# A gated cross-attention and expert block: the end of attention reordered, gates carried by the rows, a two-addition combination

## What was changed

The gates travel with the rows: a row has 132 floats, of which two are the first weight and the second weight less the first. `weigh` writes them into `rows_all`, and `scatter` also waits for them (`f_weighed`). In the routed stage `row_gate` picks the weight of each row (an expert that isn't the row's first takes the difference on top) and one more VectorE instruction multiplies `yb` by it. The combination becomes two additions of a whole group on VectorE (`combine`); ScalarE's and GpSimd's parts of it are gone, and `wtok` too. `shared_out` of groups 5 to 7 is one instruction; the bias is added earlier (`shared_bias`, in routed tiles 1 to 3).

The routing of a batch takes three steps instead of seven. The steps end at s = 31, and the drain is written out by hand on each engine, with the shared work of groups 0 and 1 spread in it. Scatters lag 15 steps instead of 17, one more stands in step 31, and the rest isn't paced by `h_done` any more. On PE, `keep_warm` adds dummy products with the identity at the start: 12, 8, twice 4, and 14.

```diff
-ROW = D + 2
+ROW = D + 4
-        LAST_STEP = TILES + 3
-        SCATTER_LAG = 17
+        LAST = TILES - 1
+        SCATTER_LAG = 15
         ROUTE_LAG = 11
-        RANKS_AT = 4
+        RANKS_AT = 2
         def steps(step):
-            for s in range(-5, LAST_STEP + 1):
+            for s in range(-5, TILES):
                 step(s)
...
+                    sp.wait_ge(r_gate, n - 3)
...
-                if b is not None and at == 2:
+                if b is not None and at == 1:
                     second_exponentials(b)
...
             steps(step)
 
+            hi_part(0)
+            row_features(LAST - 2)
+            hi_part(1)
+            probabilities(0, LAST)
+            probabilities(1, LAST)
+            sc.preload_act_table_set("silu_and_others")
+            outputs(0, LAST)
+            outputs(1, LAST)
+            shared_silu(0)
+            row_features(LAST - 1)
             hi_part(2)
+            row_features(LAST)
             expert_exponentials(NB - 1)
...
-            for g in range(GROUPS):
-                sc.wait_ge(o_in[g], 16)
-                for j in range(GT):
-                    t = GT * g + j
-                    nc.scalar.activation(y_in[g][:, j, 1, :], y_in[g][:, j, 1, :], ACT.Copy, scale=wtok[:, t, 1:2]).then_inc(o_w, 1)
...
             def scatter(t):
                 if has(t):
                     gp_.wait_ge(f_slot, t // BT + 1)
+                    gp_.wait_ge(f_weighed, 2 * (t // BT + 1))
...
+                if s == LAST:
+                    scatter(LAST + 1 - SCATTER_LAG)
                 normalise_rows(s - 1)
             steps(step)
-            rest = range(LAST_STEP - SCATTER_LAG + 1, TILES)
-            for i, t in enumerate(rest):
-                g, odd = divmod(i, 2)
-                if odd == 0 and g >= 1:
-                    gp_.wait_ge(h_done, CH * min(g, EARLY))
+            after_steps = TILES + 1 - SCATTER_LAG
+            output_bias(LAST - 1)
+            second_rstd(LAST - 2)
+            scatter(after_steps)
+            normalise_rows(LAST)
+            output_bias(LAST)
+            scatter(after_steps + 1)
+            second_rstd(LAST - 1)
+            scatter(after_steps + 2)
+            second_rstd(LAST)
+            for t in range(after_steps + 3, TILES):
                 scatter(t)
...
-            for g in range(GROUPS):
-                gp_.wait_ge(o_a, GT * g + GT)
-                gp_.wait_ge(o_w, GT * g + GT)
-                nc.gpsimd.tensor_tensor(x_res[:, GT * g:GT * g + GT, :], x_res[...], y_in[g][:, :, 1, :], ALU.add).then_inc(o_b, 1)
...
             def weigh(b):
                 after(nc.vector.reciprocal(den, den))
-                after(nc.vector.tensor_scalar(wtok[:, tiles, 0], den, tg[:, 1:2], None, ALU.mult))
-                after(nc.vector.tensor_tensor(wtok[:, tiles, 1], wtok[:, tiles, 0], e1, ALU.mult))
+                first, more = rows_all[:, tiles, D + 2], rows_all[:, tiles, D + 3]
+                nc.vector.tensor_scalar(first, den, tg[:, 1:2], None, ALU.mult).then_inc(f_weighed, 1)
+                after(nc.vector.tensor_scalar(e1, e1, 1.0, None, ALU.subtract))
+                ve.wait_ge(f_weighed, 2 * b + 1)
+                nc.vector.tensor_tensor(more, first, e1, ALU.mult).then_inc(f_weighed, 1)
...
                 if at == 0:
                     less_highest(b)
+                    first_choice(b)
                 if at == 1:
-                    first_choice(b)
-                if at == 2:
                     highest_of_rest(b)
-                if at == 3:
                     second_choice(b)
                 if at == RANKS_AT:
                     place(b)
-                if at == 5:
                     denominators(b)
-                if at == 6:
                     weigh(b)
...
+            normalise(LAST - 2)
+            row_sums(LAST)
+            row_inverses(LAST)
+            lo_part(0)
+            keep_logits(LAST - 3)
+            residual(LAST - 1)
+            second_statistics(LAST - 1)
+            lo_part(1)
             nc.vector.tensor_scalar(tg01[:, :], ...)
             nc.vector.tensor_scalar(tgbs2[:, :], ...)
+            normalise(LAST - 1)
+            residual(LAST)
+            second_statistics(LAST)
+            keep_logits(LAST - 2)
+            normalise(LAST)
+            keep_logits(LAST - 1)
+            keep_logits(LAST)
...
+                if g >= EARLY:
+                    ve.wait_ge(x_biased, g - EARLY + 1)
+                    nc.vector.scalar_tensor_tensor(xg, result_bank(g)[:, :], tg01[:, 0:1], xg, ALU.mult, ALU.add).then_inc(f_x2, 1)
+                    return
...
+            def shared_bias(g):
+                xg = x_res[:, GT * g:GT * g + GT, :]
+                nc.vector.tensor_tensor(xg, xg, tgbs2[...], ALU.add).then_inc(x_biased, 1)
...
             second_choice(NB - 1)
+            lo_part(2)
+            take_ranks(NB - 1)
+            place(NB - 1)
             denominators(NB - 1)
             weigh(NB - 1)
-            take_ranks(NB - 1)
-            place(NB - 1)
...
+            def row_gate(n):
+                nc.vector.scalar_tensor_tensor(xs_w[:, b4, :], xs_in[:, b4, :, D + 1], sched[:, 3, n:n + 1], xs_in[:, b4, :, D + 3],
+                                               ALU.not_equal, ALU.mult).then_inc(r_second, 1)
+                ve.wait_ge(r_second, n + 1)
+                nc.vector.tensor_tensor(xs_w[:, b4, :], xs_w[:, b4, :], xs_in[:, b4, :, D + 2], ALU.add).then_inc(r_gate, 1)
...
+                if 1 <= n <= GROUPS - EARLY:
+                    shared_bias(EARLY + n - 1)
                 row_index(n)
+                row_gate(n)
                 ve.wait_ge(r_y, n + 1)
-                nc.vector.tensor_tensor(yb[:, b4, :, :], ps[4 + n % 2][...], b2_all[...], ALU.add).then_inc(r_yb, 1)
+                nc.vector.tensor_tensor(yb[:, b4, :, :], ps[4 + n % 2][...], b2_all[...], ALU.add).then_inc(r_yraw, 1)
+                ve.wait_ge(r_yraw, n + 1)
+                ve.wait_ge(r_gate, n + 1)
+                nc.vector.tensor_tensor(yb[:, b4, :, :], yb[:, b4, :, :], xs_w[...], ALU.mult).then_inc(r_yb, 1)
...
-            def first_expert(g):
+            def combine(g):
                 ve.wait_ge(o_in[g], 16)
-                for j in range(GT):
-                    t = GT * g + j
-                    nc.vector.scalar_tensor_tensor(x_res[:, t, :], y_in[g][:, j, 0, :], wtok[:, t, 0:1], x_res[:, t, :], ALU.mult, ALU.add).then_inc(o_a, 1)
+                xg = x_res[:, GT * g:GT * g + GT, :]
+                nc.vector.tensor_tensor(xg, xg, y_in[g][:, :, 0, :], ALU.add).then_inc(o_a, 1)
+                ve.wait_ge(o_a, g + 1)
+                nc.vector.tensor_tensor(xg, xg, y_in[g][:, :, 1, :], ALU.add).then_inc(o_b, 1)
...
+            def keep_warm(n):
+                for _ in range(n):
+                    nc.tensor.matmul(ps[7][:, 0:P], ident[:, :], ident[:, :], start=True, stop=True)
             pe.wait_ge(ident_ready, 1)
+            keep_warm(12)
             pe.wait_ge(centre_ready, 1)
             pe.wait_ge(w_in[0], 16)
...
+            keep_warm(8)
...
                 attend(s - 1)
+                if s in (-2, -1):
+                    keep_warm(4)
                 project_qk(0, 1, s + 2)
...
                 project_v(1, s + 1)
+                if s == -2:
+                    keep_warm(14)
                 project_qk(0, 0, s + 3)
-                if s == TILES:
-                    transpose_tokens(2)
-                if s == TILES + 1:
-                    shared_hidden(1)
             steps(step)
+            transpose_tokens(0)
+            logits(LAST - 3)
+            transpose_normed(LAST - 2)
+            transpose_tokens(1)
+            transpose_probabilities(0, LAST, before_p)
+            transpose_probabilities(1, LAST, before_p)
+            shared_hidden(0, range(2))
+            attend(LAST)
+            shared_hidden(0, range(2, CH))
+            project_out(LAST)
+            logits(LAST - 2)
+            transpose_normed(LAST - 1)
+            transpose_tokens(2)
+            shared_hidden(1, range(2))
+            logits(LAST - 1)
+            transpose_normed(LAST)
+            shared_hidden(1, range(2, CH))
+            logits(LAST)
             shared_result(0)
```

More of the change, by code:

```diff
@@ L134, in flamingo_block @@
         slot = sb("slot", [P, NB, 2, BT], I32)
-        wtok = sb("wtok", [P, TILES, 2])
+        xs_w = sb("xs_w", [P, 4, SUB])
         first_e = sb("first_e", [P, E])
@@ L192, in flamingo_block @@
                                                          (qt_done, kt_done), (qT_ready, kT_ready))
+        x_biased = sem("x_biased")
         bn2_done, mv2_ready, ve2_ready, rstd2_ready = (sem(n) for n in ("bn2_done", "mv2_ready", "ve2_ready", "rstd2_ready"))
@@ L207, in flamingo_block @@
             sem(n) for n in ("r_t", "r_hi", "r_lo", "r_ix", "r_w", "r_h", "r_act", "r_y", "r_yb"))
+        r_second, r_gate, r_yraw = (sem(n) for n in ("r_second", "r_gate", "r_yraw"))
```

(39 more changed lines are left out.)

26 lines of the change are left out of this document (6 added, 20 removed).

## The program it belongs to

```python
h = layernorm(x)                              # over the 128 features
q, k, v = h @ Wq.T, ctx @ Wk.T, ctx @ Wv.T    # 16 heads of 64
q, k = layernorm(q) * qn_w + qn_b, layernorm(k) * kn_w + kn_b   # per head
a = softmax(q k / 8) v
x = x + tanh(g_xattn) * (a @ Wu.T + bu)
h = layernorm(x)
probs = softmax(h @ Wg); vals, idx = top_k(probs, 2)            # 8 experts
cw = vals / (sum(vals) + 1e-9)                # set at idx, 0 elsewhere
y_e = silu(h @ W1[e] + b1[e]) @ W2[e] + b2[e] # 512 hidden units
x = x + tanh(g_ffn) * (sum_e cw_e * y_e + 0.1 * (silu(h @ Ws1 + bs1) @ Ws2 + bs2))
```

## The kernel as it stood

| | |
|---|---|
| median of 3 runs | 624.73 us (623.86 to 626.35) |
| the profiled execution | 627.27 us, span 625.5 us |
| busy PE | 571.8 us, 91% |
| busy VectorE | 455.4 us, 73% |
| busy ScalarE | 452.4 us, 72% |
| busy GpSimd | 370.7 us, 59% |
| mean granted clock of PE | 0.971 |

### Profiler output for the unedited kernel

How to read it: one execution, slowest core, us unless ns; L and a number is a source line. 1 busy time by engine, 2 the same in 40 slices (tenths; PEclk the granted TensorE clock), 3 DMA queues, 4 the chain that set the end, 5 groups by cost and what they waited for, 6 DMA issues and landing times.

```text
span 625.5 us, 21161 instructions
## 1 busy us (share of the span) xinstructions
PE 571.8 (91%) x7642; PEld 509.5 (81%) x7642; DVE 455.4 (73%) x989; ACT 452.4 (72%) x986; POOL 370.7 (59%) x714
## 2 busy tenths in 40 slices
PE   3889999999999999999999998789699999999980
PEld 1668888888888888888888886688599999999970
DVE  4688888898999898998998987477445445455264
ACT  3688988999999899999898896564254555545570
POOL 2544655566556678778877766477245555555533
PEclk9599999999999999999999999999799999999995
DMA  7900100100100100100200000015222222222182
GB/s 234 325 8 2 36 3 19 36 20 2 53 4 18 46 28 15 49 28 15 68 10 16 16 11 19 18 45 182 59 65 73 78 77 79 74 73 82 39 320 84
DMA packets 22582, 38.01 MB, mean 61 GB/s; under 512 B 5232, under 2 KB 13040, under 8 KB 22352
## 3 DMA queue, kind: packets, MB, share of 16 engines
q1 hardware_dynamic: 17648, 27.27, 13.4%
q0 software_dynamic: 4544, 9.38, 4.2%
q10 hardware_dynamic: 288, 0.00, 0.0%
HBM read 23.17 MB, written 13.47 MB: 59 GB/s over the span
## 4 chain that ended last, share of the span: by engine, by line
PE 77%; issue 6%; DVE 6%; POOL 6%; ACT 2%; DMA 2%; POOLq 0%; SPq 0%; ACTq 0%; DVEq 0%
PE ps L1366 11%; PE ps L1129 8%; PE ps L1185 8%; PE ps L1097 7%; PE ps L1099 6%; PE ps L1098 6%; PE ps L1155 5%; PE ps L1170 4%; PE ps L1138 4%; PE ps L1350 4%; PE ps L1352 3%; PE ps L1351 3%; POOL routed L658 2%; POOL x_res L698 1%; PE ps L1339 1%
## 5 line engine op out<-in xcount | busy, mean ns | idle before, releaser
L692 POOL DMA_INDIRECT results<-spo,xs_ix x78 | 74.7, 958 | 74.6 <-DVE spo L1063 62.7
L541 ACT ACTIVATE qk_T<-ps,b_cols 128x256 f32<-128x256 f32 x156 | 61.4, 475 | 64.3 <-PE ps L1352 64.2
L413 ACT ACTIVATE qk_T<-ps,lnw 128x512 f32<-128x512 f32 x128 | 96.8, 787 | 6.7 <-PE ps L1129 6.2
L1097 PE MATMUL ps<-w_hi,xc_hi 128*128 128x512 f32 x192 | 88.7, 462 | 7.7 <-DVE w_lo L718 3.8
L775 DVE TENSOR_REDUCE ss<-wide 128x16 f32<-128x1024 f32 x64 | 77.9, 1218 | 17.3 <-ACT wide L389 15.6
L782 DVE TENSOR_TENSOR wide<-ps,rstd 128x512 f32<-128x512 f32 x128 | 87.1, 681 | 4.3 <-POOL rstd L634 4.3
L1129 PE MATMUL ps<-ident,wide 128*128 128x128 f32 x512 | 78.9, 280 | 1.7 <-DVE wide L782 0.7
L389 ACT ACTIVATE wide<-ps 128x512 f32<-128x512 f32 x128 | 76.1, 596 | 3.0 <-PE ps L1099 2.9
L1099 PE MATMUL ps<-w_hi,xc_lo 128*128 128x512 f32 x192 | 77.5, 404 | 0.0
L1098 PE MATMUL ps<-w_lo,xc_hi 128*128 128x512 f32 x192 | 76.9, 401 | 0.0
L1366 PE MATMUL ps<-w_sb,qk_T 128*128 x624 | 76.0, 275 | 0.0
(11 more groups left out here) (180 smaller groups left out, 1340.6 us busy)
## 6 DMA issues: line engine op xcount, KB each, us to landing
v_sb<-routed SPq DMA_DIRECT2D x39, 130.0 KB, 2.1
xc_in<-in_x SPq DMA_DIRECT2D x8, 256.0 KB, 3.2
xc_in<-in_ctx SPq DMA_DIRECT2D x8, 256.0 KB, 3.9
w_raw<-in_L_ffn_W SPq DMA_DIRECT2D x8, 256.0 KB, 2.5
out_x<-x_res SPq DMA_DIRECT2D x8, 256.0 KB, 2.0
x_res<-in_x SPq DMA_DIRECT2D x1, 1792.0 KB, 8.1
w_raw<-results SPq DMA_DIRECT2D x3, 512.0 KB, 4.7
rows_all<-results SPq DMA_DIRECT2D x3, 512.0 KB, 10.1
```

The lines of the kernel that those rows point to most:

```text
L413: nc.scalar.activation(qk_T[:, n, 4 * j:4 * j + 4, :].rearrange("p a n -> p (a n)"), ps[6 + j][:, :], ACT.Identity, bias=lnw[:, 2 * n + 1: ...
L692: gp_.indirect_dma_start(out=results[:, :], out_offset=bass.IndirectOffsetOnAxis(ap=xs_ix[:, b4, a:a + 1], axis=0), in_=yb[:, b4, a, :], i ...
L1097: nc.tensor.matmul(out_bank, xc_hi[:, t % XD, src, :], w_hi[:, w, cols[j]], start=True, stop=False)
```

## A guess before measuring

PE was taken to bound steady attention and the routed stage, GpSimd's scatters the end of attention, the combination the tail. Terms -1.0 + 7 - 8.4 - 1.5 + 0 - 6.4 = -10.3 took 624.73 to 614.4 us; range 606.5 to 620.

## On the chip

Run time went down by 2.4%.

The changed kernel takes 610.98 us (median of 9 runs, 609.59 to 613.87), the kernel before, beside it, 626.31 (10 runs, 623.86 to 628.84): a ratio of 0.976 (0.974 to 0.979), 15.3 us less where 10.3 were forecast. The time came nearer to its forecast (614.4) than the saving did, since the forecast stood on 624.73 for the kernel before, and beside the new one it took 1.6 us more. The profiled execution went from 627.27 to 612.92 us, its span from 625.5 to 611.2.

What follows compares the result with a forecast made beforehand.

Steps and rivals of the forecast that it cites:

- the likeliest case (611 to 618): Whole kernel: the forecast with packing at +4 to +8 us gives 611 to 618; chance 0.50.
- the next (605 to 611): Whole kernel: packing the routing costs nothing or under +4 us, giving 605 to 611; chance 0.25.
- Start (-1.0): Start of the kernel: dummy products raise PE's clock, saving 1.0 us; bounds -2 and +2.
- Packing (+7): Attention steps: routing packed into three steps lengthens them, about +7 us together; bounds 0 and +8.
- packing is free: Rival, attention steps: same instruction count, so packing costs nothing or nearly; 607.4, chance 0.25 with under +4.
- End of attention (-8.4): End of attention: fewer scatters left and started earlier, last landing 436.3 against 444.70; -8.4 us, bounds -5 and -10.
- Without the weights' wait it would be -10: End of attention: if the last scatters need not wait for batch 3's weights, the saving is 10 us.
- Clock after the gap (-1.5): Start of routed stage: PE's wait shrinks from 7 us to 2, clock holds, -1.5 us; bounds 0 and -1.6.
- Routed stage (0): Routed tiles: VectorE's added 0.95 to 1.0 us per tile is covered by idle time; 0 us, bound +2.
- VectorE becomes the bound: Rival, routed stage: instructions held for scatter issues give +70 us, 684; chance 0.04 slower, 0.03 about no change.
- Tail (-6.4): After PE's end: VectorE's combination ends at 612.3 against 618.8 for GpSimd's; -6.4 us, bounds -5.5 and -7.

Runs made afterwards that it cites:

- packed_only: The kernel before with only the routing of batches 0 to 2 packed into three steps: 633.82 us, ratio to before 1.010.
- chain_short: The changed kernel with a shorter chain to batch 3's slots and weights (logits, ranks and weights earlier): 608.74 us, ratio to before 0.970.
- warm_gap: The changed kernel with eight dummy products where PE waits for the first routed rows: 611.99 us, ratio to before 0.976.
- tail_on_vector: The kernel before with the whole combination on VectorE, ScalarE's and GpSimd's parts left out of its tail: 623.83 us, ratio 0.995.
- gpsimd_last: The changed kernel with one tiny GpSimd memset behind the last addition: 616.59 us, ratio to before 0.984.

## Afterwards

### Why the prediction was right, and where it was not

- **Direction and size.** Forecast 614.4, measured 611.0: inside 606.5 to 620, on the border between the likeliest case (611 to 618) and the next (605 to 611), whose condition, packing free or under +4, did not hold. The saving was half as large again as forecast. In the pair of traces the terms missed by 4.0 in sum: the tail by -4.4, the steps by -2.3, the start by -1.1, the end of attention by +2.0, the clock by +1.6, the routed stage by +0.2. Errors of both signs made the total look better than its parts.
- **Start (-1.0).** The clock rose as said (to 1.00), and step 0 came 2.1 us earlier in the pair, but the execution of before was a late one: over all traces the difference is 1.1. So the size was right as far as these traces tell. What the sum put at nothing are the 2.1 us that the dummies gave later, between steps 0 and 31. They go with 2.0 us fewer unexplained gaps of PE; why, no run shows.
- **Packing (+7).** The mechanism held: three long steps of 12.34, 12.09 and 12.81 us between scores, and 11.15 in the quiet ones. Measured alone it is +7.7, beside the dummies +7.0; the +4.7 of the pair has the dummies' 2.1 in it. Without the gaps it is 5.1 to 6.2, so the term was 1 to 2 too high. A packed batch is 3.8 over three quiet steps (4.3 forecast). A spread one was 3.0 over eight (92.20 - 8 x 11.15), where my sum gave 1.9 and I let that pass; 1.07 of it were two gaps (0.52 and 0.55), and without them it is 1.9. Batch 0 then costs +2.1 (2.2 forecast), batch 1 +1.3 (2.2), the last +2.5 (2.9). With the gaps, steps 11 to 19 took 93.18, not 94.4. The rival "packing is free" fell with packed_only.
- **End of attention (-8.4).** 2.0 of it didn't come. Measured from the scores of step 31 (388.26 before, 390.89 after), batch 3's routing begins after 20.1 us instead of the forecast 19.3, since `logits(31)` stands behind two hidden parts of group 1 and runs at 410.39; the weights are ready after 27.2 instead of 26.7. GpSimd takes them up 0.8 us after they are ready, where I had no delay, the 16 scatters take 0.5 more (19.51 us instead of 19.05 from first to last), and the last lands 2.80 us after its start (`438.38 2.80 DMA` in the chain) instead of 2.28; from landing to the first layer it is 0.3 less. The steps were there, and all but the last a little dearer. "Without the weights' wait it would be -10" was borne out: chain_short, without the wait, has 51.4 us from the scores of 31 against 61.09 before, -9.7.
- **Clock after the gap (-1.5).** Missed. The forecast took PE's shorter wait to be short enough. The waits before the first rows were 1.46 and 0.76 us in the kernel after, and the clock fell behind them. What the forecast put on a held clock shows in the traces: both chain_short and warm_gap had `row_out` 1.5 earlier with the clock at 1.00. In warm_gap's time it doesn't show.
- **Routed stage (0).** Right in size. A tile takes 3.52 us on average, as before, VectorE keeps 0.70 of its 0.84 idle, and the multiply's 39 instances take 0.424 to 0.426 us. But the prediction had the multiply run beside scatters, and in 38 of 39 tiles it doesn't: the tile's scatter waits for it, and the one of the tile before is over, as at 576.72, between the issues that end at 576.11 and begin at 577.41. So "VectorE becomes the bound" did not happen, and its dearest part had no occasion to. The rule of the Trainium skill ("GPSIMD Engine Reference", key points) would lengthen instructions with two SBUF inputs there. The trace has other instances of them beside scatter issues: the gate instruction L1068 takes 0.21 to 0.22 us with or without one, L985 0.69 both ways, and `shared_bias` (L990) 0.68, 0.72 and 0.75. So beside indirect DMA issues these lost 0.06 us at most. Beside GpSimd's additions they did lengthen; in tail_on_vector, without those, none of the 64 products of the combination took over 0.352 us, against up to 1.35 before.
- **Tail (-6.4).** The additions came as worked out, 4.9 us after PE against a forecast 5, and gave 6.6. The step that failed is the one that isn't in it: that the span ends a fixed time after the last addition. It was 6.7 us and became 2.5, because GpSimd's drain no longer ends last. tail_on_vector (2.5 after VectorE's last) and gpsimd_last (6.75 after GpSimd's last) show it from both sides.

### What to carry to other kernels

Look at what ends the last queue, not only at the last useful instruction: an engine with a slow closing drain should be given its last work early, and the final additions and stores to others. A packed stage can lose time where it stands and still be what lets the scatters behind it start; price both together. The start of one traced execution can be off by a microsecond: compare it with other programs that share the stretch. When a gap of PE is cut, read the clock after it: waits of 1.46 and 0.76 us still let it fall here, waits of 0.50 and 0.52 didn't.

### What the runs showed that I had not expected

- GpSimd's closing drain ends 6.4 to 6.5 us after GpSimd's last instruction, whether that is an addition (before), a memset (gpsimd_last) or a scatter (the changed kernel and tail_on_vector); VectorE's ends within 0.1 us of its last instruction. The recorded lengths (6.6, 7.8 and 8.9 us) differ only by how early the record starts.
- One memset of 0.10 us behind everything else on GpSimd made the span end 4.4 us later, counted from PE's end.
- PE pauses of 0.2 to 1.5 us inside a series of matmuls, with nothing to wait for, sum to 2 to 6 us of attention and differ from program to program and between executions of one program. They set how finely any reordering can be judged here.
